# A recurrent gate, LoRA experts and a routed expert layer on one core: fixed places for experts, four weight buffers, and a bias per token

## The diff under test

Tile e (0 to 7) holds the first 128 rows of expert e, and tiles 8 to 14 the rows beyond, so the first eight experts are known without routing and their loads wait for no result of it. In the last block there are four weight buffers (two of them the memory of the recurrent weights and of the gate inputs, free by then), and tiles 0 and 1 get their rows by matmuls with 0/1 matrices from the rows on the core. The second bias is no longer a two-row matmul in each tile: at the end of a block the weights of each token's experts (three parts, 96 ranks) are multiplied with the bias table and added. The last block's output is stored in quarters. Gates, sampling and routing are spread a little differently over the head's steps, and the last tile's second layer is split over two steps.

```diff
-DOWN = [(k, w, a) for k in range(K) for w, a in PARTS] + [(None, None, None)]
+DOWN = [(k, w, a) for k in range(K) for w, a in PARTS]
+UP_HALF = DOWN + [(None, None, None)]
-DOWN_CUT = {3: (0, 5), 4: (5, 13)}
+DOWN_CUT = {3: (0, 5), 4: (5, 12)}
...
+        ring_w = [wm[:, 0], wm[:, 1],
+                  whh[:, :, :, :].rearrange("p w k n -> p (w k n)").rearrange("p (a b n) -> p a b n", a=2, b=2),
+                  gi[:, :, :, :, :].rearrange("p a m b t -> p (a m b t)").bitcast(F16).rearrange(
+                      "p (a b n) -> p a b n", a=2, b=2)]
...
+                if j < E:
+                    return slice(j, j + 1)
+                if j == E:
+                    sp.wait_ge(S["eid_done"], f + 1)
+                e = sp.value_load(eid[0:1, j - E:j - E + 1], min_val=0, max_val=E - 1)
...
+            f = FB - 1
+            sp.wait_ge(S["h_ready"], FB * FT + 1)
+            load_block(f)
+            store_out(f - 1)
+            for j in range(LAST_RING):
+                load_up(f, j)
+                load_down(f, j)
+            sp.wait_ge(S["scattered"], FB * B * 2 * 16)
+            load_rows(f, 2)
+            load_rows(f, 3)
+            for j in range(NT):
+                if 4 <= j + 2 < NT:
+                    load_rows(f, j + 2)
+                if j + LAST_RING < NT:
+                    load_up(f, j + LAST_RING)
+                if j and j + LAST_RING - 1 < NT and j + LAST_RING - 1 >= LAST_RING:
+                    load_down(f, j + LAST_RING - 1)
+                if j:
+                    store_y(f, j - 1)
+            store_y(f, NT - 1)
+            store_last(f)
...
+            def pick_rows(f, j):
+
+                pe.wait_ge(S["x2_lo"], (f + 1) * B)
+                pe.wait_ge(S["hot_done"], j + 1)
+                for a in range(2):
+                    for k in range(K):
+                        for b in range(B):
+                            i = mm(bank_g[a][:, k * P:(k + 1) * P], x2s[b][:, a, k * P:(k + 1) * P], hot[:, j, b],
+                                   start=(b == 0), stop=(b == B - 1))
+                i.then_inc(S["xt_mm"], 1)
...
             def last_down(f, i):
-                if i == 0:
-                    down(f, NT // 2, 0, 3)
-                    down(f, NT // 2, 0, 4)
+                if i < 2:
+                    down(f, NT // 2, 0, 3 + i)
                 if i >= 5:
                     b = i - 5
+                    pe.wait_ge(S["mix_out"], f + 1)
                     pe.wait_ge(S["combined"], f * B + b + 1)
                     for k in range(K):
-                        r = nc.tensor.transpose(bank[b][:, k * P:(k + 1) * P], got[b][0][:, k * P:(k + 1) * P], idt[:, :])
+                        nc.tensor.transpose(bank[b][:, k * P:(k + 1) * P], got[b][0][:, k * P:(k + 1) * P], idt[:, :])
+                        r = mm(bank[b][:, k * P:(k + 1) * P], b2w[:, k * P:(k + 1) * P], mixt[:, b],
+                               start=False, stop=True, skip_group_check=True)
...
+                if s == 20 and f == FB - 1:
+                    link(V.tensor_tensor_scan(count, ones_f[:, :], ones_f[:, :], 0.0, ALU.mult, ALU.add))
+                    for j in range(PICKED):
+                        link(ts_(in_tile[:, j], slot_f[:, :, :], 1.0 - P * j, None, ALU.add))
+                        link(tt_(equal, count.unsqueeze(1).unsqueeze(1).to_broadcast([P, B, 2, P]),
+                                 in_tile[:, j].unsqueeze(3).to_broadcast([P, B, 2, P]), ALU.is_equal))
+                        tt_(hot[:, j], equal[:, :, 0], equal[:, :, 1], ALU.add).then_inc(S["hot_done"], 1)
+                        dve.wait_ge(S["hot_done"], j + 1)
...
+                if s == 22:
+                    dve.wait_ge(S["top_prob"], f * 2 + 2)
+                    link(tt_(tw[:, :, :, :], pick[:, :, :, :], tpr[:, 1].unsqueeze(3).to_broadcast([P, B, 2, E]), ALU.mult))
+                    link(tt_(dense[:, :, :], tw[:, :, 0], tw[:, :, 1], ALU.add))
+                if s == 23:
+                    if f == 0:
+                        dve.wait_ge(S["mix_zero"], 1)
+                    parts = mix[:, :, :].rearrange("p b (c e) -> p b c e", c=3)[:, :, :, 0:E]
+                    link(V.tensor_copy(parts[:, :, 0:2], dense[:, :, :].unsqueeze(2).to_broadcast([P, B, 2, E])))
+                    tt_(parts[:, :, 2], dense[:, :, :], parts[:, :, 0], ALU.subtract).then_inc(S["mix_done"], 1)
```

More of the change, by code:

```diff
@@ L44, with ring, loads @@
 assert NT == 15 and HEAD + NT * SLOT + TAIL == FT
+PICKED, LAST_RING = 2, 4
+def ring(f):
+    return LAST_RING if f == FB - 1 else 2
+def loads(f, j):
+    if f < FB - 1:
+        return f * (ODD if j % 2 else EVEN) + j // 2 + 1
+    return (FB - 1) * (EVEN, ODD, 0, 0)[j % LAST_RING] + j // LAST_RING + 1
 VISITS = (0, 7, 6, 5, 1, 4, 3, 2)
@@ L59 @@
 BASE_CUT = {2: (0, 8), 3: (8, 16), 4: (16, 24), 5: (24, 26), 6: (26, 34), 7: (34, 38), 8: (38, 43), 9: (43, 48)}
-SAMPLE_CUT = {12: (0, 6), 13: (6, 12), 14: (12, 18), 15: (18, 19), 16: (19, 20), 17: (20, 27), 18: (27, 34),
-              19: (34, 41), 20: (41, 48)}
+SAMPLE_CUT = {12: (0, 6), 13: (6, 12), 14: (12, 18), 16: (18, 25), 17: (25, 30), 18: (30, 36), 19: (36, 42),
+              20: (42, 48)}
 UP_CUT = {-1: (0, 5), 0: (5, 12), 1: (12, 19), 2: (19, 26)}
-DOWN_CUT = {3: (0, 5), 4: (5, 13)}
+DOWN_CUT = {3: (0, 5), 4: (5, 12)}
 RW = P + E
+RANKS = 96
 GRID_CHAIN = 2 + K
@@ L162, in adaln_ffn_kernel @@
         x1s = sb("x1s", [P, 2, K, B, FT], F16)
-        brow = sb("brow", [P, 2, 3 * D], F16)
+        brow = sb("brow", [P, 2, 2 * D], F16)
+        b2w = sb("b2w", [RANKS, D], F16)
+        mix = sb("mix", [P, B, RANKS], F16)
+        mixt = sb("mixt", [RANKS, B, P], F16)
         bg = sb("bg", [P, E], F32)
@@ L201, in adaln_ffn_kernel @@
         place = sb("place", [P, B, E], F32)
+        past = sb("past", [P, B, E], F32)
+        beyond = sb("beyond", [P, E], F32)
+        own_at = sb("own_at", [P, E], F32)
+        over_at = sb("over_at", [P, E], F32)
         slot_f = sb("slot_f", [P, B, 2], F32)
@@ L211, in adaln_ffn_kernel @@
         warm = sb("warm_col", [P, 1], F32)[:, :]
+        tail = wbase[:, 0].rearrange("p k n -> p (k n)")
+        hot = tail[:, 0:PICKED * B * P].rearrange("p (j b n) -> p j b n", j=PICKED, b=B)
+        equal = tail[:, PICKED * B * P:(PICKED + 2) * B * P].rearrange("p (b c n) -> p b c n", b=B, c=2)
+        tail32 = wbase[:, 1].rearrange("p k n -> p (k n)").bitcast(F32)
+        count, in_tile = tail32[:, 0:P], tail32[:, P:P + PICKED * 2 * B].rearrange("p (j b c) -> p j b c", j=PICKED, b=B)
+        ring_w = [wm[:, 0], wm[:, 1],
+                  whh[:, :, :, :].rearrange("p w k n -> p (w k n)").rearrange("p (a b n) -> p a b n", a=2, b=2),
+                  gi[:, :, :, :, :].rearrange("p a m b t -> p (a m b t)").bitcast(F16).rearrange(
+                      "p (a b n) -> p a b n", a=2, b=2)]
+        spare_rows = hxs[:, FB % 2].rearrange("p a k b t -> p (a k b t)")
+        ring_b = [brow[:, 0], brow[:, 1], spare_rows[:, 0:2 * D], spare_rows[:, 2 * D:4 * D]]
         h_in = na[:, 0:K * B // 2].rearrange("p a o -> p (a o)")
@@ L290, in adaln_ffn_kernel @@
         gi_in = [sem("gi_in_a"), sem("gi_in_b")]
-        up_in = [sem("up_in_a"), sem("up_in_b")]
-        down_in = [sem("down_in_a"), sem("down_in_b")]
+        up_in = [sem(f"up_in_{i}") for i in range(LAST_RING)]
+        down_in = [sem(f"down_in_{i}") for i in range(LAST_RING)]
         rows_in = [sem("rows_in_a"), sem("rows_in_b")]
@@ L312, in up_at, with weights @@
             return slice(at % HALF, at % HALF + D)
+        def weights(f, j):
+            return ring_w[j % ring(f)]
         def uses(f, h, par):
@@ L386, in _ @@
                     sp.wait_ge(S["b2_split"], 1)
-                    sp.dma_start(down_rows[:, :, :], b2_rows).then_inc(S["row_stored"], 16)
+                    sp.wait_ge(S["mix_zero"], 1)
+                    for row, a in ((0, 0), (32, 1), (64, 0)):
+                        sp.dma_start(b2w[row:row + E], b2_rows[:, a]).then_inc(S["b2_in"], 16)
                 if s in ROW_STORE and ROW_STORE[s]:
@@ L400, in _ @@
                 sp.wait_ge(gi_stored[q], 16 * 5)
-            sp.wait_ge(S["row_stored"], 16 * 3)
+            sp.wait_ge(S["row_stored"], 16 * 2)
             sp.wait_ge(S["zeroed"], 16 * NT)
@@ L406, in _, with expert_of @@
             up_bias = up_rows.rearrange("a (e g) n -> e a (g n)", e=E)
-            def expert_of(j):
-                e = sp.value_load(eid[0:1, j:j + 1], min_val=0, max_val=E - 1)
+            def expert_of(f, j):
+                if j < E:
[3 more added lines that the diff above has]
+                e = sp.value_load(eid[0:1, j - E:j - E + 1], min_val=0, max_val=E - 1)
                 return bass.ds(e, 1)
             def load_up(f, j):
-                par = j % 2
+                at = j % ring(f)
                 if f or j > 1:
[L416 to L420, removed]
+                    sp.wait_ge(S["up_mm"], 2 * (f * NT + max(j + 1 - ring(f), 0)))
+                e = expert_of(f, j)
```

(140 more changed lines are left out.)

18 lines of the change are left out of this document (9 added, 9 removed).

## The program it belongs to

```python
# condition: a GRU over time, 512 steps, one after the other
h_new = (1.0 - z) * n + z * h              # r, z, n from x[t] @ W_ih and h @ W_hh
# first layer: base weight plus the two best of 8 LoRA experts of rank 16
x = x + ffn0(gru(cond, x))
# second layer: linear sampling along the width by a grid, then the two best of 8 experts
top_vals, top_idx = jax.lax.top_k(x @ gate_w.T + gate_b, 2)
routing = softmax(top_vals)
for e in range(8):
    h = x @ w1[e].T + b1[e]
    y = h[:, 0::2] * sigmoid(1.702 * h[:, 0::2]) * (h[:, 1::2] + 1.0)
    out = out + (y @ w2[e].T + b2[e]) * sum(routing * (top_idx == e))
x = x + out
```

## Where the time went without the edit

| what | value |
|---|---|
| median of 3 runs | 1951.42 us (1949.58 to 1952.88) |
| the profiled execution, its time | 1942.08 us |
| its span | 1940.3 us |
| TensorE matmul busy | 1672.9 us (86%) |
| VectorE busy | 1370.8 us (71%) |
| ScalarE busy | 762.0 us (39%) |
| from 1730 to 1760 us: matmul busy, granted clock | 13.27 us of 30, 0.66 |
| from 1800 to 1900 us: matmul busy, DMA share | 97.88 us of 100, 0.97 (357 GB/s) |
| wait of the first recurrent matmuls for VectorE, 466 to 1725 us | 103.8 us in 97 waits |

### Its profile

The page is one execution under the profiler, slowest core; times in us unless marked ns, Lnnn a source line. Parts: engine busy times, 40 slices in busy tenths (PEclk is TensorE's granted clock), DMA queues, the critical chain, the costliest instruction groups (busy, mean ns, idle before and its releaser), DMA issues. The chain is left out here.

```text
span 1940.3 us, 90689 instructions
## 1 busy us (share of the span) xinstructions
PE 1672.9 (86%) x38509; PEld 1082.3 (56%) x38509; DVE 1370.8 (71%) x6283; ACT 762.0 (39%) x2700; POOL 306.6 (16%) x588
## 2 busy tenths in 40 slices
PE   6888788878789999968799999978799999767995
PEld 5666666655455655555455655555456656433442
DVE  6888888888777777778777777778677777741222
ACT  5555566543233434332333333323333333322332
POOL 2222222221210111121211111021201111210001
PEclk9999999999999999999999999999999999998997
DMA  6444443342354655331554655240655554248994
GB/s 248 158 172 178 149 166 150 150 183 90 113 202 165 227 184 213 121 82 54 187 184 175 237 181 193 73 128 12 227 188 198 185 200 155 75 120 304 367 357 153
DMA packets 113623, 334.90 MB, mean 173 GB/s; under 512 B 41920, under 2 KB 42168, under 8 KB 100800
## 3 DMA queue, kind: packets, MB, share of 16 engines
q1 hardware_dynamic: 108096, 312.31, 44.9%
q0 software_dynamic: 5120, 16.78, 2.6%
HBM read 263.74 MB, written 65.32 MB: 170 GB/s over the span
## 5 line engine op out<-in xcount | busy, mean ns | idle before, releaser
L496 PE MATMUL bank_g<-whh,hs_early 128*32 128x256 f16 x8192 | 318.3, 275 | 195.9 <-DVE hs_early L1039 186.9
L1314 POOL COPY hxs<-hs 128x32 f16<-128x32 f16 x512 | 232.5, 454 | 1380.0 <-DVE hs L1044 1376.1
L764 ACT ACTIVATE rz<-pre 128x32 f32<-128x32 f32 x512 | 119.2, 233 | 740.4 <-DVE pre L1027 739.4
L496 PEld LDWEIGHTS bank_g<-whh,hs_early 128*32 128x32 f16 x8192 | 171.9, 96 | 373.7 <-DVE hs_early L1039 367.2
L1025 DVE STREAM_TRANSPOSE xt<-bank_g 128x256 f32<-128x256 f32 x512 | 230.6, 450 | 187.4 <-PE bank_g L502 178.2
L640 PE MATMUL bank<-wm,wih 128*128 128x512 f16 x1440 | 351.3, 384 | 2.5 <-issue 1.4
L509 PE MATMUL bank_g<-whh,hs 128*32 128x128 f16 x16384 | 320.3, 219 | 5.5 <-issue 5.4
L502 PE MATMUL bank_g<-whh,hs 128*32 128x256 f16 x8192 | 313.3, 273 | 0.4
L509 PEld LDWEIGHTS bank_g<-whh,hs 128*32 128x32 f16 x16384 | 282.3, 97 | 8.9 <-issue 6.9
L764 ACT ACTIVATE seq_h<-na 128x16 f32<-128x16 f32 x512 | 111.6, 218 | 256.3 <-DVE na L1033 256.3
L640 PEld LDWEIGHTS bank<-wm,wih 128*128 128x128 f16 x1440 | 126.8, 98 | 150.0 <-issue 21.0
(11 more groups left out here) (150 smaller groups left out, 1853.2 us busy)
## 6 DMA issues: line engine op xcount, KB each, us to landing
wm<-moe_split SPq DMA_DIRECT2D x60, 1536.0 KB
wm<-moe_split SPq DMA_DIRECT2D x60, 1024.0 KB
wm<-moe_split SPq DMA_DIRECT2D x60, 512.0 KB
wm<-in_w_moe SPq DMA_DIRECT2D x16, 1536.0 KB, 7.0
moe_split<-wm SPq DMA_DIRECT2D x16, 1536.0 KB, 6.4
wih<-x_rows SPq DMA_DIRECT2D x60, 256.0 KB, 7.5
y_rows<-wih SPq DMA_DIRECT2D x60, 256.0 KB, 5.0
xr<-in_x SPq DMA_DIRECT2D x16, 512.0 KB, 7.3
```

The source lines that it names most:

```text
L496: mm(bank_g[0][32 * j:32 * j + 32, 0:2 * P], early_cols[:, 4 * B * k:4 * B * k + 32], whh[:, 1, k, at:at + 2 * P], start=(k == 0), stop=False)
L764: return nc.scalar.activation(dst, src, func, **kw)
L1314: Q.tensor_copy(hxs[:, par, :, :, :, col].rearrange("p s k b -> p s (k b)"), hs_new).then_inc(S["h_kept"], 1)
```

## On the chip

The edit saved 1.5% of the run time.

The changed kernel takes 1920.21 us (median of 8 runs, 1914.65 to 1924.78), the kernel before, run beside it, 1949.63 us (8 runs, 1944.92 to 1952.88): a ratio of 0.9846, 95% interval 0.9829 to 0.9863, or 29.4 us less. The profiled execution took 1922.72 us, its span is 1920.9 us.

A forecast was written before the change was run, and what follows sets the result against it. It took TensorE without idle time beside the recurrence, and unhidden latency plus nearly full TensorE and DMA in the last block, as bounds; -7, -3, +2, -9, -7 and -2 us gave about -26 us: 1925 us, range 1911 to 1938.

The forecast's parts named there:

- Rows picked on the core: Start of the last block: picking tiles 0 and 1 by matmuls takes about 10 us instead of 19.8: -9 us.
- The way to a slower kernel that the forecast named: 12.6 MB early weights delay block input and scatter 10 us, routing stretches heads 3 us a block: 1957 us; slower 0.05.
- The last block's tiles: Fifteen last tiles, 154.5 us: four buffers without stalls and 0.2 us less a tile give 146 to 148 us: -7 us.
- Beside the recurrence: Blocks 1 to 3: dropping the bias matmul, 0.17 us 14 times each, -7 us; last tile's split -3 us; routing +2 us.
- The forecast's 2 us for routing: Heads of blocks: about eight small added VectorE operations a block, near 0.2 us each, where steps wait for VectorE: +2 us.
- The end: After the last transposes, 7.8 us: storing quarters as finished saves 3 us, new bias matmuls cost 1 us: -2 us.

## Afterwards

### Why the prediction was right, and where its terms were off

The forecast was 1925 us, 26 us less than before; measured were 29.4 us less. The direction, the range and the total held. The main cause is the last block, which nothing hides: 237.4 and 240.4 us from the GRU's last step to the end in two profiles of the kernel before, 217.9 us in that of the changed kernel. Two parts make most of it. The first tile started 7.2 to 9.1 us sooner because its rows no longer go through DRAM: with these picks alone taken out, the first up matmul came 11.0 us later and the kernel took 1936.5 us in place of 1920.2. The fifteen tiles took 10.6 to 11.7 us less, of which 5.5 us are the two-row bias matmul. That the total came so close is in part luck: the tiles gave about 4 us more than forecast, and the blocks beside the GRU, from which 8 us were expected, gave little of them.

- **Rows picked on the core.** Forecast: 10 us from the row numbers to the first matmul where 19.8 us had passed, 9 us gained. The trace shows 10.8 us, and the first up matmul 44.3 us after the last GRU step where it was 51.6 and 53.4 us. Right in mechanism and size. Not seen: with four buffers and early weights but no picks the start was worse than before, 21.9 us from the row numbers to the first up matmul. The way to a slower kernel that the forecast named, early weights in front of the scatter, fits these 2 us, though it was not tried alone; it had been sized at 10 us, and the picks took the first rows off it. The 1957 us given for that way don't follow from its terms: 10 us and three times 3 us on top of 1925 make 1944.
- **The last block's tiles.** Forecast: 7 us, from four buffers that take the edge off the DMA, and 0.2 us less a tile. The tiles gained 10.6 and 11.7 us. Three errors stand in it. The 154.5 us given for fifteen tiles ended at the fourteenth tile's second layer; with the fifteenth it was 159.5 us. The two-row matmul was sized at 0.2 us, from a step beside the GRU that grew by 0.17 us; here, where nothing runs beside it, a tile got 0.42 us shorter, and with that matmul put back in the last block alone a tile took 9.93 us again, 5.5 us in all. And the buffers had no part: with two in place of four the kernel took 1921.6 us and a tile 9.51 us, the same as with four, with the DMA engines busy 98% of the time. That share, read as a limit, was the wrong step. What remains of the gain, about 5 us, is row waits (2.5 us in the first profile before) and the start: from the first up matmul to the first full second layer 20.3 us before and 18.0 us after, where the clock was low for less time. That the rows now load ahead of the next weights fits the waits' end and was not tried alone.
- **Beside the recurrence.** Forecast: 7 us for the bias matmul, 3 us for the last tile's split, less 2 us for routing. The step sizes came out as forecast, 3.37 to 3.20 us and 4.45 to 3.20 us, and undoing both savings made the kernel 8.5 us slower. Yet blocks 1 to 3 took 1259 to 1265 us in five executions with the changed code there, and 1260 and 1265 us in two of the code before. The step that failed is that a shorter step shortens the block by as much: single steps lengthened by late instructions or late data take back 7 to 9 us more than before. The forecast's 2 us for routing can't be told apart: the heads of blocks 1 to 3 took 284.8 and 289.3 us before and 286.8 us after. Part of what was lost is the tail, the nine steps that gather the results back. Its first step now ends 1.25 us sooner, the gathered rows don't, and ScalarE, which scales them between the steps in program order, has to wait. In the timeline of ScalarE it waits 1.5 us at the tail of block 3 of the changed kernel, and not at all at those of blocks 1 and 3 before (first block 3 after, then block 1 before):

```profile
1690.75 0.72 ACT L866 ACTIVATE xr<-xr,tpr 128x512 f32<-128x512 f32 x1 [1.52 <-DMA x1s<-y_rows,slot_u]
```

```profile
850.41 0.71 ACT L764 ACTIVATE xr<-xr,tpr 128x512 f32<-128x512 f32 x1
```

  That step takes 4.98 us in place of 3.28 in block 3 and 5.04 in place of 3.29 in block 1, nearly all that the split had saved in three blocks. It is not so each time: in the kernel that had the two-row matmul back in the last block alone, and is the same up to there, that step took 3.3 to 3.6 us in all three blocks. The other part is TensorE's waits for its next instructions, 12.3 us in blocks 1 to 3 against 8.0 and 9.6 us in the two profiles before (13 to 17.5 us in the other profiles of changed code).
- **The end.** Forecast: 3 us from storing in quarters, less 1 us for the new bias matmuls. Measured: 3.7 us (7.0 to 3.4 us after the last addition) less 1.8 to 1.9 us, since each quarter's turn grew from 2.6 to 3.0 us. Right, as the traces have it; neither was undone by itself.

Open: the profiles account for 19.4 us (the first pair) or 28.4 us (with the second profile of before), the medians say 29.4, interval 26.7 to 33.3. The blocks beside the GRU differ by some us from execution to execution of one kernel, and why long steps add up to more in the changed code (21 to 26 us against 13 and 15) is not settled: with 64 matmuls put in ahead of block 1 the long steps moved and their sum stayed at 21.3 us.

### What to carry to other kernels

Where a last block has nothing beside it, take its first rows from what still lies on the core: a product with a 0/1 matrix cost 3 us of TensorE and replaced a round trip through DRAM that held the start by 11 us. A high DMA share is no evidence of a wait; look at what TensorE waits for, and try the smaller buffer count before giving it credit. A shorter step in a chain of steps is worth its saving only as far as transfers and instructions that don't get shorter keep up, so compare the ends of blocks as well as the steps.

### What the runs showed of the hardware

- A matmul of two rows and 512 columns isn't cheap for having two rows: it cost 0.42 us in a stream in which 12 full ones with 128 rows took 2.59 us, 0.22 us each. The Trainium skill, "TensorE: Matmul & The Clock Gate", section "Back-to-back issue gap", gives N / 2.4 + 2.5 ns for a single matmul at the high clock, which is 0.216 us at 512 columns; the twelve agree with that, and not with the 131 ns that the section gives for a sustained stream. The two-row one costs twice as much: 0.32 us of itself and 0.10 us in what follows it.
- TensorE waited for its next instructions at fixed places: one step of block 1 was 2.0 to 3.9 us too long in four executions of code that is the same up to there (among them the kernel that had the two-row matmul back in the last block alone), and in none of the two of the kernel before; with 64 matmuls put in ahead, that step was on time and TensorE waited 0.2 to 1.4 us at other places. In eight profiles all 123 such waits of over 0.3 us in blocks 1 to 3 ended 1.2 to 1.7 us after a packet of 16 KB on the instruction queue had landed. The Trainium skill, "Runtime: NRT & Kernel Launch", section "Instruction fetch mechanics", says that instructions stream in blocks of 16 KiB and that crossing a boundary is mostly hidden. The profile's instruction queue moved 302 packets and 4.95 MB, 16 KB each, which agrees with the blocks; that crossings are hidden agrees with most of the some 217 packets of blocks 1 to 3 and not with the 10 to 19 in a profile that such a wait follows. Why these are late and the others not was not shown.
- With a DMA share of 0.98 at 367 GB/s TensorE was busy 99.89 of 100 us; a share of 0.97 to 0.98 at 357 to 363 GB/s in the kernel before went with waits for rows.
- After 14.9 us without a matmul the granted clock was at its lower level (0.50, 1.2 GHz) and the first twelve up matmuls took 5.30 us. With the picks ahead of them it was low in part of that stretch or not at all: they took 4.43 us in the changed kernel, 4.67 us with two weight buffers and 2.76 us in the three other kernels with picks. At 2.4 GHz twelve took 2.7 us.
